# Position table copied into the score bank by ScalarE for odd units, in place of four TensorE transposes

## The diff under test

The constants of the middle pack gain the transposed table `pos_rows` (128 x 128). For odd units, but for unit 1 of the first image, whose bank the warm-up matmuls use after the scores of unit 0, ScalarE copies that table four times over into the PSUM bank in one instruction. It does so at the start of slot u for unit u+1, ahead of the other steps of that slot, once VectorE is done with unit u-1. That makes 31 copies. The score matmuls wait for it and accumulate onto it. Even units and unit 1 keep the transposes. The scratch space for dynamic transfers is set to 4096 bytes, where it was left at its default.

```
+    out["pos_rows"] = out["pos"].T
...
+        def laid(i, u):
+            return u % 2 == 1 and (i, u) != (0, 1)
+
+        def times_laid(i, u):
+            return (CH * i + u - 1) // 2
...
                 free(pe, "diff_ready", CH * i + u - 1)
                 o = s_ps[u % 2]
-                for r in range(R):
-                    mm(o[:, r * P:(r + 1) * P], pos_turned, cs["ident"][:, :], is_transpose=True, start=r == 0, stop=False, skip_group_check=True)
+                if laid(i, u):
+                    pe.wait_ge(sm["pos_ready"], times_laid(i, u))
+                else:
+                    for r in range(R):
+                        mm(o[:, r * P:(r + 1) * P], pos_turned, cs["ident"][:, :], is_transpose=True, start=r == 0, stop=False, skip_group_check=True)
...
+            def lay_pos(i, u):
+                act.wait_ge(sm["diff_ready"], CH * i + u - 1)
+                a(s_ps[u % 2][:, :].rearrange("p (r x) -> p r x", r=R), cs["pos_rows"][:, :].unsqueeze(1).to_broadcast([P, R, P]),
+                  ACT.Copy).then_inc(sm["pos_ready"], 1)
...
                 for u in range(CH):
+                    for i, v in ahead(u + 1, cur, nxt):
+                        if laid(i, v):
+                            lay_pos(i, v)
                     for step in first.get(u, []):
...
-    nc = bacc.Bacc("TRN2", target_bir_lowering=False, num_devices=1)
+    nc = bacc.Bacc("TRN2", target_bir_lowering=False, num_devices=1, dynamic_dma_scratch_size=4096)
```

More of the change, by code:

```diff
@@ L207 @@
     "weights": ("conv",),
-    "middle": ("pick", "sel", "fh", "wv", "b_v", "v_ones", "pos", "fh32", "fw", "even_head", "odd_head", "low_rows", "high_rows"),
+    "middle": ("pick", "sel", "fh", "wv", "b_v", "v_ones", "pos", "pos_rows", "fh32", "fw", "even_head", "odd_head", "low_rows", "high_rows"),
     "last": ("wa", "b_out", "re_rows", "im_rows", "amp_w", "amp_b", "pha_w", "pha_b", "inv_w", "inv_h", "wx"),
@@ L333, in build @@
             rec_ready quo_ready atan_ready arg_ready trig_ready g_ready p_done p_ready y_done x2_ready
-            s_done diff_ready prob_ready tr_done probT_ready pv_done even_ready au_ready att_ready att_done
+            pos_ready s_done diff_ready prob_ready tr_done probT_ready pv_done even_ready au_ready att_ready att_done
             out_ready out_stored mid_in conv_in""".split()
```

## The computation

```
x = x + conv3x3(sign(gn(x)), sign(w))          # NHWC, 32 x 64 x 64 x 32
n = gn(x)
q, k, v = split(n[..., :16] windows of 8x8 @ w_qkv.T + b_qkv)   # 4 heads of 4
sim  = einsum('bhic,bhjc->bhij', q * hc ** -0.5, k) + pos_emb    # 64 x 64 per head and window
x1   = einsum('bhij,bhjc->bhic', softmax(sim, -1), v)
x2   = abs(irfft2(f(abs(F), angle(F)))), F = rfft2(n[..., 16:])
x = x + concat(x1, x2) @ proj_w.T + proj_b
```

## Where the time went without the edit

| | |
|---|---|
| median of 3 runs | 256.6 us (255.03 to 256.67) |
| profiled execution | 256.07 us; its slowest core's span 254.3 us |
| spans of the 8 cores | 248.5 to 254.3 us |
| busy PE / DVE / ACT / POOL | 221.4 / 195.0 / 160.6 / 104.6 us |

### Its profile

How to read it: one execution, slowest core, us unless ns; L and a number is a source line. 1 busy time by engine, 2 the same in 40 slices (tenths; PEclk the granted TensorE clock), 3 DMA queues, 4 the chain that set the end, 5 groups by cost and what they waited for, 6 DMA issues and landing times.

```text
span 254.3 us, 5765 instructions; the slowest of 8 cores (248.5 to 254.3 us)
## 1 busy us (share of the span) xinstructions
PE 221.4 (87%) x2219; PEld 165.7 (65%) x2219; DVE 195.0 (77%) x367; ACT 160.6 (63%) x290; POOL 104.6 (41%) x167
## 2 busy tenths in 40 slices
PE   5785796828999999999999998899999878999891
PEld 1432473617857778778767787677778756877671
DVE  1055597794478989999958999999568989877862
ACT  2242742865768778985745899737759895856400
POOL 0005054878408362596280445971933180420000
PEclk9999999975999999999999999999999999999998
DMA  6990147899994000010799100209990000003003
GB/s 152 222 263 5 43 107 223 155 242 306 218 214 74 0 3 3 21 66 30 224 218 221 56 3 0 84 3 276 220 240 17 0 0 4 3 0 86 0 0 85
DMA packets 11756, 25.97 MB, mean 102 GB/s; under 512 B 1360, under 2 KB 6608, under 8 KB 11600
## 3 DMA queue, kind: packets, MB, share of 16 engines
q1 hardware_dynamic: 11584, 25.32, 40.3%
q10 hardware_dynamic: 144, 0.26, 0.4%
HBM read 17.19 MB, written 8.39 MB: 101 GB/s over the span
## 4 chain that ended last, share of the span: by engine, by line
PE 50%; DVE 12%; ACT 11%; issue 6%; DMA 6%; SPq 5%; POOL 0%; ACTq 0%; DVEq 0%; POOLq 0%
PE t_ps L629 9%; PE s_ps L618 8%; PE o_ps L640 6%; PE a_ps L524 4%; DMA qk_rows<-qk_blocks 4%; PE s_ps L621 3%; PE a_ps L596 3%; ACT probT L867 3%; PE a_ps L597 3%; DMA qk_op<-qk_rows 3%; PE a_ps L563 2%; DVE smax L1250 2%; PE a_ps L662 2%; DVE prob L1259 2%; SPq L427 2%
## 5 line engine op out<-in xcount | busy, mean ns | idle before, releaser
L861 ACT ACTIVATE prob<-prob 128x512 f32<-128x512 f32 x64 | 40.3, 630 | 22.7 <-DVE prob L1259 22.3
L1250 DVE TENSOR_REDUCE smax<-s_ps 128x8 f32<-128x512 f32 x64 | 43.4, 678 | 14.2 <-PE s_ps L621 14.2
L867 ACT ACTIVATE probT<-t_ps 128x512 f32<-128x512 f32 x64 | 37.8, 591 | 18.4 <-PE t_ps L629 18.1
L618 PE MATMUL s_ps<-c_first,c_middle 128*128 128x128 f32 x256 | 42.0, 288 | 8.2 <-DMA qk_op<-qk_rows 7.0
L1259 DVE TENSOR_TENSOR prob<-s_ps,smax 128x512 f32<-128x512 f32 x64 | 44.3, 692 | 2.2
L629 PE MATMUL t_ps<-c_first,prob 128*128 128x128 f32 x256 | 39.9, 279 | 6.3 <-ACT probT L867 6.3
L618 PEld LDWEIGHTS s_ps<-c_first,c_middle 128*128 128x128 f32 x256 | 29.0, 146 | 18.1 <-issue 8.1
L629 PEld LDWEIGHTS t_ps<-c_first,prob 128*128 128x128 f32 x256 | 27.7, 144 | 8.4 <-issue 5.4
L640 PE MATMUL o_ps<-probT,v_op 128*32 128x128 f32 x512 | 27.4, 287 | 0.3 <-ACT probT L867 0.3
L621 PE MATMUL s_ps<-qk_op 96*128 96x128 bf16 x256 | 25.3, 221 | 0.0
L621 PEld LDWEIGHTS s_ps<-qk_op 96*128 96x128 bf16 x256 | 20.2, 99 | 0.8
(11 more groups left out here) (154 smaller groups left out, 448.3 us busy)
## 6 DMA issues: line engine op xcount, KB each, us to landing
qk_op<-qk_rows SPq DMA_DIRECT2D x24, 256.0 KB, 8.9
qk_rows<-qk_blocks SPq DMA_DIRECT2D x9, 512.0 KB, 3.7
qk_op<-qk_rows SPq DMA_DIRECT2D x6, 512.0 KB, 7.9
out<-out_sb SPq DMA_DIRECT2D x8, 256.0 KB, 6.4
xin<-x SPq DMA_DIRECT2D x6, 256.0 KB, 9.3
qk_op<-qk_rows SPq DMA_DIRECT2D x8, 192.0 KB, 6.3
qk_rows<-qk_blocks SPq DMA_DIRECT2D x3, 384.0 KB, 5.7
c_last<-in_last SPq DMA_DIRECT2D x1, 1105.0 KB, 15.1
```

What stands on the lines that cost most here:

```text
L618: mm(o[:, r * P:(r + 1) * P], pos_turned, cs["ident"][:, :], is_transpose=True, start=r == 0, stop=False, skip_group_check=True)
L861: a(prob[:, u % RING, :], prob[:, u % RING, :], ACT.Exp).then_inc(sm["prob_ready"], 1)
L867: a(probT[:, u % 2, :], t_ps[:, :], ACT.Copy).then_inc(sm["probT_ready"], 1)
L1250: st.did(v_.tensor_reduce(smax[:, u % 2, :], seg, AX.X, ALU.max))
```

## Expected

The limit was taken to change by stage: TensorE from 125 to 145 us, VectorE and ScalarE fuller from 145 to 165. With 7.5 us gained, 3.5 given back and VectorE catching part, 4.5 us came off: 252.1 us, range 247 to 258.

## Measured

New time over old: 1.039, so slower.

The changed kernel takes 265.75 us (median of 4 runs, 264.86 to 268.45) against 256.55 us before: the ratio is 1.039, with a 95% interval of 1.030 to 1.048. It is slower by 9.2 us, where 4.5 us less was forecast.

The account below looks back on a forecast made before the run.

Parts of the forecast that it names:

- The copy is hidden where TensorE limits: Odd units where TensorE limits: each 0.591 us copy, issued a slot early, fits ScalarE's idle time before the score matmuls.
- The place looked at: Timeline at 115.30 to 119.12 us: the copy would start at 115.30, inside 2.11 us of ScalarE idle time before 117.41.
- The gain: Dropped transposes in 31 odd units: at most 15.2 us of TensorE time, of which some 7.5 us on the path.
- The load of the copies: 31 ScalarE copies, 18.3 us in all; where ScalarE limits, 6 times 0.59 gives back 3.5 us.
- the stretches named: Three stages like 145 to 165 us, with some two odd units each in the ScalarE part of the chain.
- The sum: Whole kernel: 7.5 us gained, 3.5 us given back, part of the rest caught by VectorE; 4.5 us taken off.
- a part that VectorE catches: Part of the rest of the gain is caught by VectorE; no size of its own was given.
- The strongest way to the other side: ScalarE late at most odd units, TensorE standing before score matmuls; ten copies exposed, about 261 us; slower by over 1%: 0.18.

## Afterwards

### Why the prediction was wrong

The main cause: TensorE stands before the score matmuls of odd units and waits for a copy that ScalarE could have made earlier, but that stands behind other work in its queue. In the changed kernel this is 21.6 us of standing, in 19 of 31 odd units. With the copy moved up in ScalarE's queue, right behind the exponential that waits for the same thing, and nothing else changed, the standing is 8.8 us and the kernel takes 259.1 us instead of 265.8. Against the kernel before on the same chip (256.1) that is a loss of 3.0 us, so 6.2 of the 9.2 us are gone with the place in the queue alone.

- **"The copy is hidden where TensorE limits" is the step that failed.** The reason given was that the copy needs only what the exponential before it in the queue needed. That is true of its own semaphore. But ScalarE works in order, and between that exponential and the copy stand the copies of values, in some slots, and the copy of the transposed probabilities. This last one waits for TensorE's transposes. So the copy can't run until TensorE has finished the transposes just ahead of the matmuls that need the table: a hand-over from TensorE to ScalarE and back, with two copies of 0.6 us in it. In seven of the 19 places ScalarE was idle for this, and they make 6.0 us of TensorE's standing, 0.7 to 0.9 us each. The five longest stands, 2.0 to 2.6 us each and 11.4 us in all, came another way: ScalarE had no pause there, and the copy was late behind value copies of 1.1 us, a load of ScalarE's function tables (1.28 us) ahead of the exponential, or both. The Trainium skill ("TensorE: Matmul & The Clock Gate", Architectural detail) says that ScalarE and VectorE take their queues strictly first in, first out; the trace agrees, as the copy ran at 199.13 us though its bank was free at 195.79.
- **The place looked at was of the wrong kind.** The copy was shown to fit into idle time of ScalarE ahead of the score matmuls whose transposes begin at 119.12 us. Counted in order these belong to the 25th of the 64 units, unit 8 of the second image: an even unit, which gets no copy; the changed kernel still runs its four transposes, at 120.37 us. The place also had room: TensorE had other matmuls for some 3 us after the transposes of probabilities. In a slot with little more than the weighing, TensorE is back at the scores 0.9 us after its transposes began, and it stands.
- **The gain was over-sized.** The removed transposes were to give 7.5 us, by their share of the chain. With the table left out for odd units, neither transposed nor copied, the kernel took 253.3 us, 2.8 us less than before. VectorE, busy for 19.57 of the 20 us from 145 to 165 us, then held more of the chain (21% of it, 12% before), TensorE waited 4 us more before the probabilities' transposes, and the clock was 0.958, 0.970 before. A line's share of the chain says how long it was last; it doesn't say how far behind the next engine is.
- **The load of the copies came out near its size.** 3.5 us were set for six copies that ScalarE can't hide. Full copies into a spare tile that nobody waits for cost 3.2 us over the kernel without table, with some 1.5 us of noise on the difference. That it was six of them, and in the stretches named, is not shown; the match may be luck.
- **The sum did not give the 4.5 us that were taken.** 7.5 less 3.5 is 4.0 us, and a part that VectorE catches makes it less, not more. This half microsecond is small beside the miss.
- **The sum missed the term of the wait.** A short copy of one column in the same place, with TensorE waiting for it, cost 4.65 us over the kernel without table. Wait and full copy together cost 12.0 us, 4.2 us more than the two one by one; why they add up to more was not taken apart further. A longer ScalarE queue makes the thing waited for later, which fits.
- **The strongest way to the other side was named, with too low a price and chance.** It was ScalarE late at most odd units with TensorE standing in order: 261 us, within a chance of 0.18 for slower. Measured were 19 of 31 odd units and 265.8 us. Ten exposed copies of 0.59 us would already give 262.5, and the stands were longer than a copy: 21.6 us in 19 of them is 1.14 us each. The rows to weigh it were in the profile before: ScalarE's 18.4 us of idle time in front of the copy of the transposed probabilities, ended by TensorE, said that the new copy would often come right behind a fresh result of TensorE.
- **The clock was left out, and is a smaller part.** After 2.61 us of standing at 197 us TensorE ran at the 1.2 GHz level, granted 0.50 from 200 to 205 us, and four transposes of the table took 1.06 us there, where they took 0.66 at the full clock. The Trainium skill ("TensorE: Matmul & The Clock Gate", What's actually happening) says that the throttled state is the default and that activity releases it; this trace agrees so far as the clock fell behind three of the five long stands: it was 0.50 from 162 to 168 us, 0.50 from 200 to 208 and 0.66 from 215 to 220, where the kernel before had 1.00 in all of 125 to 225 us. Behind the stand at 108 us it stayed at 1.00, and from 55 to 60 us it was low in the kernel before too (0.50). With the four dropped transposes put back as fillers ahead of the wait, the mean clock rose from 0.943 to 0.959, and the kernel still took 263.4 us, 7.7 above before. And the kernel with the copy moved up had the same 0.943 as the changed one in the profiled runs (0.946 against 0.938 over all), at 6.6 us less time. It took 2.6 us more than the kernel with full copies into a spare tile and no wait, whose clock was 0.961. So, as an estimate, the lower clock and the remaining wait together cost about 2.6 us there. How much of the 9.2 us is the clock's own part stays open.

Even with the copy moved up the change doesn't pay: 2.8 us gained by the dropped transposes stand against 3.2 us for the copies and 2.6 us (259.1 less 256.5) for what is left of the wait and its clock.

### What to carry to other kernels

When work moves to another engine, ask not only what the moved instruction needs but what stands ahead of it in that engine's queue, and whether that waits for the engine which was to be relieved. Count also what keeps that engine busy just before: here the longest stands came where ScalarE had a backlog. Put the instruction right behind the last thing that frees its operands. When you look for a place in the timeline, make sure that the change touches that unit, and take the one with the least room. And measure the removed work alone first: here it bounded the whole gain at 2.8 us.

### What the runs showed of the hardware

- 14.7 us of added transposes on TensorE, ahead of a wait, did not lengthen the kernel (263.4 us against 265.8). TensorE's standing fell from 21.6 to 11.9 us, and the granted clock was higher with them, 0.959 against 0.943.
- Of TensorE's five stands of 2.0 to 2.6 us in the changed kernel, three were followed by a stretch at the lower clock that the kernel before did not have (granted 0.50 from 162 to 168 us, 0.50 from 200 to 208, 0.66 from 215 to 220; before 1.00 from 125 to 225 us), and the one that ended at 108 us by none (1.00 from 108 to 115 us).
- The same ScalarE copy of 128x512 f32 took 587 and 597 ns (medians of 31 in two kernels) into PSUM and 625 ns into SBUF. The Trainium skill ("ScalarE: Activation LUTs", Step-by-step) holds PSUM for the faster destination of the two; the trace agrees. A copy of one column took 194 ns, a third of the full one, so about 0.4 us of the 0.6 go with the size.
